# Exchanging the two column parts of a graph layer's edges, and moving its class ends by one tile

## What was changed

The early part of layer two takes the columns 160 to 399 instead of 0 to 239, and the late part the columns 0 to 159 instead of 240 to 399; both keep their numbers of columns. The classes of the early part end at tiles 1, 5 and 14 instead of 2, 6 and 15. With the first class of one tile, GpSimd waits for the two halves of tile 0 instead of the four of tiles 0 and 1 ahead of its first gather, and 24 tiles of the table are cleared instead of 23.

```diff
-SORTS = [(0, 0, 72, 4, 4, 13), (0, 72, 128, 4, 4, 11), (0, 200, 200, 2, 4, 26), (1, 0, 240, 4, 5, 6), (1, 240, 160, 4, 5, 6)]
+SORTS = [(0, 0, 72, 4, 4, 13), (0, 72, 128, 4, 4, 11), (0, 200, 200, 2, 4, 26), (1, 160, 240, 4, 5, 6), (1, 0, 160, 4, 5, 6)]
 EARLY, LATE = 3, 4
-CLASS_TILES = (2, 6, 15)
+CLASS_TILES = (1, 5, 14)
 CLASSES_OF = [(), (), (), CLASS_TILES, (12,)]
...
             pool.wait_ge(decoded, EARLY + 1)
             pool.wait_ge(part_ready, 1)
-            for q in range(Z_BUFS):
-                pool.wait_ge(z_stored[q], 32 * (2 * CLASS_TILES[0] // Z_BUFS))
+            for q in range(2 * CLASS_TILES[0]):
+                pool.wait_ge(z_stored[q], 32)
             pool.wait_ge(nhot_used, CHUNKS_BEFORE[EARLY])
```

## What the kernel has to compute

```python
h = relu(layernorm(x))
out = h @ w_self.T
weights = einsum('rb,bio->rio', coefficients, bases)     # 16 matrices 128x128
row, col = src, dst
msg[e] = h[col[e]] @ weights[edge_type[e]]
x = x + out.at[row].add(msg)
```

## The kernel as it stood

| | before |
|---|---|
| time, median of 3 runs | 1209.87 us (1206.22 to 1210.26) |
| the profiled execution's own time | 1205.0 us |
| its span | 1203.2 us |
| PE (TensorE) busy | 952.2 us (79%) |
| POOL (GpSimd) busy | 819.3 us (68%) |
| DVE (VectorE) busy | 799.7 us (66%) |
| ACT (ScalarE) busy | 469.9 us (39%) |
| gathers of layer two on POOL, 392 of them | 393.2 us, and 174.0 us idle before them |
| granted TensorE clock, mean | 0.912 |

### One profiled run, no edit

One profiled execution on the slowest core, in us unless ns is written; L12 is line 12 of the kernel. 1 busy time (PEld: TensorE's weight loads), 2 busy tenths in 40 slices (PEclk: granted clock), 3 DMA queues, 4 the chain that ended last, 5 costly groups with the idle time before them and its releaser, 6 DMA issues.

```text
span 1203.2 us, 15327 instructions
## 1 busy us (share of the span) xinstructions
PE 952.2 (79%) x3911; PEld 523.7 (44%) x3911; DVE 799.7 (66%) x2360; ACT 469.9 (39%) x1383; POOL 819.3 (68%) x815
## 2 busy tenths in 40 slices
PE   4777657987760759976679998999999998769686
PEld 2443324543330647755544444555544443223233
DVE  7895558965569989994643443888866665445343
ACT  7443312654310018883414333777732211112122
POOL 0177767777767777777742457777777777777773
PEclk9688877999885879996879999999999999999999
DMA  4443432443332434544318886111112112121112
GB/s 102 125 136 107 137 93 76 144 132 112 110 97 79 123 101 145 179 129 128 111 46 256 261 274 198 49 47 47 47 49 52 51 52 51 52 53 51 53 51 76
DMA packets 53238, 125.84 MB, mean 105 GB/s; under 512 B 15984, under 2 KB 26881, under 8 KB 52777
## 3 DMA queue, kind: packets, MB, share of 16 engines
q0 software_dynamic: 32512, 66.55, 20.8%
q1 hardware_dynamic: 19873, 55.94, 14.5%
q10 hardware_dynamic: 770, 2.37, 0.6%
HBM read 70.59 MB, written 54.20 MB: 104 GB/s over the span
## 4 chain that ended last, share of the span: by engine, by line
POOL 24%; PE 19%; DVE 14%; issue 8%; DMA 2%; ACT 2%; SPq 0%; ACTq 0%; POOLq 0%; DVEq 0%
POOL gathered L546 21%; PE ps L1303 8%; PE ps L1411 5%; POOL gathered L520 4%; DVE scratch L975 3%; DVE node_hot L1054 3%; PE ps L1250 2%; DVE spare L873 2%; DMA gathered<-h_table,row_of 1%; PE ps L1272 1%; PE ps L1274 1%; DVE gathered L970 1%; PE ps L1308 1%; DVE gathered L965 1%; DMA z_table<-spare 1%
## 5 line engine op out<-in xcount | busy, mean ns | idle before, releaser
L520 POOL DMA_INDIRECT gathered<-h_table,row_of x416 | 424.4, 1020 | 191.1 <-issue 120.1
L546 POOL DMA_INDIRECT gathered<-z_table,row_of x392 | 393.2, 1003 | 174.0 <-issue 116.7
L1303 PE MATMUL ps<-node_hot,spare 128*128 128x506 f32 x864 | 385.1, 600 | 45.0 <-ACT spare L698 41.6
L1054 DVE TENSOR_SCALAR node_hot<-iota_f,key_of 128x506 f32<-128x506 f32 x432 | 223.7, 531 | 164.8 <-PE ps L1303 158.0
L1308 PE MATMUL ps<-node_hot,gathered 128*128 128x506 bf16 (+1 forms) x1248 | 247.0, 356 | 103.5 <-DMA gathered<-h_table,row_of 76.0
L1303 PEld LDWEIGHTS ps<-node_hot,spare 128*128 128x128 f32 x864 | 162.1, 192 | 251.2 <-issue 251.2
L1308 PEld LDWEIGHTS ps<-node_hot,gathered 128*128 128x128 bf16 x1248 | 127.7, 106 | 206.8 <-issue 142.7
L698 ACT COPY spare<-gathered 128x128 f32 x432 | 98.1, 295 | 260.6 <-SPq L494 196.8
L612 ACT ACTIVATE scratch<-scratch,code_b 125x208 f16<-125x208 f16 (+1 forms) x328 | 114.3, 430 | 175.3 <-DVE scratch L991 175.3
L621 ACT ACTIVATE gathered<-gathered,code_b 125x128 f16<-125x128 f16 x240 | 103.8, 517 | 153.6 <-DVE gathered L965 153.6
L1054 DVE TENSOR_SCALAR node_hot<-iota_h,key_of 128x506 bf16<-128x506 f16 (+1 forms) x416 | 107.3, 330 | 22.7 <-PE ps L1308 22.4
(11 more groups left out here) (227 smaller groups left out, 710.4 us busy)
## 6 DMA issues: line engine op xcount, KB each, us to landing
z_table<-spare SPq DMA_DIRECT2D x50, 448.0 KB
z_table<-zeros_z SPq DMA_DIRECT2D x23, 896.0 KB
gathered<-h_table,row_of POOLq DMA_INDIRECT x416, 2.9
gathered<-z_table,row_of POOLq DMA_INDIRECT x392, 2.6
z_table<-spare SPq DMA_DIRECT2D x50, 52.0 KB
z_table<-zeros_z SPq DMA_DIRECT2D x23, 104.0 KB
h_table<-gathered SPq DMA_DIRECT2D x1, 1092.0 KB
w_table<-spare SPq DMA_DIRECT2D x2, 512.0 KB, 7.6
```

The lines of the kernel that those rows point to most:

```text
L520: pool.indirect_dma_start(place.rearrange("p j d -> p (j d)"), None, h_table, bass.IndirectOffsetOnAxis(ap=row_of[s][:, k:k + 1], axis=0)) ...
L546: pool.indirect_dma_start(whole_rows[0:n, k % RING_SLOTS, :], None, z_table, bass.IndirectOffsetOnAxis(ap=row_of[s][0:n, c:c + 1], axis=0) ...
L1054: V.tensor_scalar(node_hot_of[s][:, n % HOTS[s], :], (iota_f if s >= EARLY else iota_h)[:, 0:WIDE[s]], key_of[s][:, k:k + 1], None, ALU.is ...
L1303: last = T.matmul(psf[:, bass.ds(offs[i], WIDE[s])], stage[:, n % STAGES, :], node_hot_of[s][:, n % HOTS[s], :], start=False, stop=False, ...
```

## A guess before measuring

GpSimd's indirect gathers of layer two were taken as the bound; 24 gathers ahead at 1.267 us each save 30 us (24 with one group of tile 0, 34 with three), giving 1180 us, range 1173 to 1190.

## Measured

New time over old: 0.9749, so faster.

The changed kernel takes 1181.03 us (median of 4 runs, 1175.58 to 1181.40), the kernel before 1209.41 us (4 runs, 1206.22 to 1210.26). By the medians the kernel is 28.4 us faster, a quotient of 0.9765. The ratio estimated from the single runs is 0.9749 with a 95% interval of 0.9718 to 0.9780; this estimate, and those further down, need not equal the quotient of two medians. The profiled execution of the changed kernel took 1181.4 us, its span is 1179.6 us.

What follows compares the result with a forecast made beforehand.

Steps and rivals of the forecast that it cites:

- What bounds the stage: Layer two: GpSimd's gathers, 372 in 485.7 us, set the end; TensorE's 40 idle us leave room, barely.
- Which edges the columns hold: Early part of layer two: columns 160 to 399 hold at least 6,800 edges with tiles 0 to 4, probably two tile-0 groups.
- When the waits end: GpSimd in layer two: two groups from about 639 us, next wait ends at about 656, then no wait.
- How far ahead: Layer two's gathers by 698.25 us: 10 plus 34 instead of 20, 24 ahead at 1.267 us each, 30 us.
- The collision with the stores: While layer two's table is stored: added gathers share the DMA engines with the stores, which may cost a few us.
- The class ends: Early part of layer two: one tile less, so the next wait ends some 3.6 us earlier, at about 656 us.
- The expected way to slower: Layer two: group 1 already waits for tile 13's store near 694 us, about 12 gathers fewer, about 1225 us; slower 0.03.

## Afterwards

### Why the prediction was right, and which of its steps were off

The main cause: in layer two GpSimd issues 392 gathers at one per 1.25 to 1.4 us, and this row of gathers sets the end. Before, it stopped twice, for 10.55 and 20.16 us, because its groups needed tiles of the table that were not yet stored. With the exchanged columns it stops once, for 3.99 us. The changed kernel takes 1181.03 us instead of 1209.41; with only the two stops put back it takes 1206.77 us, with the columns alone exchanged 1179.79 us, and with the class ends alone moved 1213.78 us. So the columns bring all of it. That the forecast of 1180 us lies within about 1 us of the median is in part luck: the runs of the changed kernel spread over 5.8 us, and the end of layer one, which the forecast did not treat, over 9.7 us in five profiles.

- **What bounds the stage.** The forecast was that the gathers set the end and TensorE has room for rows that come earlier. Right: TensorE's waits for staged rows in layer two fell from 41.6 to 15.8 us, by nearly what GpSimd gained, and 15.8 us are left. That room is nearly used up: from 640 us on, the chain of work that ended last, followed back from the last instruction, runs for 48.3% through gathers and 11.2% through TensorE's adding matmuls in the changed kernel, but for 22.1 and 39.9% with the columns alone exchanged. The row read as the last gather, at 1182.99 us, was the last but one; the last started at 1184.24 and ended at 1185.11, so the rate was 1.309 us and not 1.306. This touched no other step.
- **Which edges the columns hold.** From where the groups waited before, the forecast took that the first 240 columns hold few edges of the first tiles, that columns 160 to 399 hold at least 6,800 edges with tiles 0 to 4, and that probably two groups could go out on tile 0 alone. Right: ten gathers go out ahead of the 3.99 us wait, and no group waits behind it. The two groups were a guess: that one group of five gathers, and not two, went out ahead of the 10.55 us wait says only that columns 0 to 239 hold fewer than 1,280 edges with tiles 0 and 1, which leaves at least some 720 of tile 0's 2,000 (an estimate, 50,000 edges over 25 tiles) in the columns from 240 on, and that is one group. Counted in the inputs (`dst` as 125 x 400, modulo 25), columns 0 to 239 hold 680 edges with tiles 0 and 1 and 2,911 with tiles 0 to 5; columns 160 to 399 hold 1,791 with tile 0 and 8,053 with tiles 0 to 4, that is 2.8 and 12.6 groups of 640. In sorted `dst`, column c holds on average tile c/16 + 5.4, so the high columns hold the first tiles of the next partition's nodes.
- **When the waits end.** Forecast: about 639 and 656 us. In the changed kernel's trace they end at 648.62 and 665.23, but there the computation of the table's first tile began at 636.2 us instead of 627.8. Without these 8.4 us it is 640.2 and 656.8. The forecast credited 3.6 us to one tile less; counted from that first matmul the first gather came 2.5 us earlier than before and the end of the second wait 2.8 us.
- **How far ahead.** Forecast: 24 gathers when the old second wait would have ended, worth 1.267 us each, 30 us. At 706.43 us (8.2 us behind 698.25, about as far as the stage is behind) the changed kernel starts its 44th gather, so 43 are out instead of 20: 23 ahead, which at 1.267 us are 29.1 us. The gathers' stretch fell from 542.4 to 512.9 us, by 29.5. The waits within it fell by 26.7 us, from 30.7 to 4.0, and the gathers' own durations by 3.2 us, from 393.2 to 390.0; that second part is not shown to be the change's doing, since the kernel with the waits put back has 390.6.
- **The collision with the stores.** The forecast allowed a few us because the added gathers share the DMA engines with the stores of the table. Nothing of it is seen: from the first to the last matmul that computes the table it took 104.9 us before (627.8 to 732.7) and 105.0 us after (636.2 to 741.2), while the DMA engines' busy share in that stretch rose from 81 to 87%.
- **The class ends.** The forecast credited the earlier class ends with an earlier start and an earlier second signal, and did not price them against the columns. That credit was wrong in its use: with the columns exchanged and the class ends left alone the kernel took 1179.79 us, within its spread (1170.72 to 1184.38) the same. It starts 2.56 us later and saves the 3.99 us wait.

The expected way to slower, a group 1 that already waits for tile 13, did not come about with the exchanged columns. Something close to it came with the class ends alone: too few edges of tile 0, so that already the first group waited for tile 4, 38.53 us.

The Trainium skill, in "DMA: Bandwidth & Descriptors", section "SWDGE vs HWDGE vs iDMA", says that for DMAs issued from GpSimd software on that engine computes the descriptors. The trace fits this: the gathers cost GpSimd's time rather than the DMA engines', 0.94 us of GpSimd for most of them and 0.30 us between two, while the DMA engines are 20% busy from 846 us on. What GpSimd does in the 0.94 us no trace here shows.

### What to carry to other kernels

Where an engine that sets the end works through a list whose items become ready over time, look at what it waits for between items, and put first into its list what becomes ready first; here the same 392 gathers in another order took 28.4 us off 1209.41 by the medians. The columns of sorted data need not line up with its classes, so read or count which part holds the early items before cutting finer classes: a class too small to fill one group made the kernel slower. A gain at the start of a stage arrives at its end only as far as the next engine has idle time, so read that idle time too; here TensorE waited 41.6 us for rows before and 15.8 us are left, and what a further lead of the gathers would bring was not run.

### What was not expected of the hardware

A gather of layer one took 0.95 us, or more than twice that, beside the same lines of VectorE in both kernels; it seems to depend on the moment at which it meets them. The two timelines of POOL near 206 us, before and then after:

```profile
206.41 0.95 POOL L520 DMA_INDIRECT gathered<-h_table,row_of  x1 [0.30 <-issue]
207.66 0.95 POOL L520 DMA_INDIRECT gathered<-h_table,row_of  x1 [0.30 <-issue]
```

```profile
205.76 2.25 POOL L520 DMA_INDIRECT gathered<-h_table,row_of  x1 [0.30 <-PE ps L1308]
208.31 0.94 POOL L520 DMA_INDIRECT gathered<-h_table,row_of  x1 [0.30 <-issue]
209.55 2.25 POOL L520 DMA_INDIRECT gathered<-h_table,row_of  x1 [0.30 <-issue]
```

In the second, every other gather took 2.25 us for several rounds while VectorE repeated its work of about 3.8 us: either three gathers of 1.25 us (3.75 us) fall on one such round, or a long and a short one (2.25 and 0.94 us with two pauses of 0.30, 3.79 us). From its 105th gather, at 205.16 us before and 204.50 after, to its 141st the kernel before needed 49.3 us and the changed one 57.7; the three kernels of the experiments needed 57.7 to 57.9. The five profiles ended layer one at 617.9, 619.2, 625.5, 625.7 and 627.6 us, and 619.2 and 625.7 belong to two kernels that differ only behind that point, so this is a variation of layer one and no part of the change. Nor does this stretch alone settle it: the kernel that ended layer one at 619.2 us, the one with the waits put back, was slow in it too (57.8 us), but its 209th gather waited 0.3 us for the row numbers that VectorE decodes, where the other four waited 4.4 to 5.4 us. The Trainium skill, in "SBUF — State Buffer", section "SBUF: two separate sides", says that certain VectorE instructions (those in a mode that uses two ports) lock GpSimd out of a shared port, so that it cannot write descriptors. The traces do not decide whether this is it: long gathers stand beside VectorE's work, but so do short ones, with VectorE busy for 42.5 us before and 39.2 us after of the 46 us from 200 to 246, and which instruction held a gather was not isolated here.
